# An adjacency kernel's loading stage: weights ahead of the adjacency in one queue, and one 8-bit mask per tile turned as 8-bit floats

**Profiler page.** The page is one execution under the profiler, slowest core; times in us unless marked ns, Lnnn a source line. Parts: engine busy times, 40 slices in busy tenths (PEclk is TensorE's granted clock), DMA queues, the critical chain, the costliest instruction groups (busy, mean ns, idle before and its releaser), DMA issues. The chain is left out here.

```text
span 1028.2 us, 22310 instructions
## 1 busy us (share of the span) xinstructions
PE 856.5 (83%) x8326; PEld 588.5 (57%) x8352; DVE 796.7 (77%) x1447; ACT 694.8 (68%) x885; POOL 195.7 (19%) x303
## 2 busy tenths in 40 slices
PE   2547799999968979357988995958999999999996
PEld 2436566666634757342555553624776677677675
DVE  3986778888844576667898876668999999999991
ACT  3976667666642010343777886537999999999995
POOL 1005100000044993500211002010111211211111
PEclk9557999999989999785999998987999999999999
DMA  8910000000000000000000002693000000000000
GB/s 339 412 66 1 1 1 1 1 0 1 1 11 1 2 1 1 1 1 1 1 1 2 1 1 83 173 256 73 13 12 10 20 10 10 11 20 10 11 23 13
DMA packets 24928, 40.97 MB, mean 40 GB/s; under 512 B 2080, under 2 KB 21792, under 8 KB 22816
## 3 DMA queue, kind: packets, MB, share of 16 engines
q1 hardware_dynamic: 20272, 35.92, 11.0%
q10 hardware_dynamic: 4592, 4.20, 1.2%
HBM read 31.72 MB, written 8.39 MB: 39 GB/s over the span
## 5 line engine op out<-in xcount | busy, mean ns | idle before, releaser
L1568 ACT ACTIVATE arena<-arena,row_min 128x2048 fp8e4<-128x2048 f32 x128 | 257.8, 2015 | 15.0 <-DVE row_min L1544 15.0
L1484 PE MATMUL psum<-arena 128*128 128x512 f16 x512 | 157.5, 394 | 27.8 <-DVE row_min L1544 16.9
L1544 DVE CUSTOM_DVE_ANT_0 arena<-psum,arena 128x1024 f32<-128x1024 f32 x128 | 156.4, 1224 | 20.3 <-ACT arena L1568 10.3
L1544 DVE CUSTOM_DVE_ANT_0 arena<-psum,arena,row_min 128x1024 f32<-128x1024 f32 x128 | 162.4, 1279 | 1.0 <-PE psum L1484 1.0
L1497 PEld LDWEIGHTS psum<-byte_bit,arena 128*128 128x128 fp8e4 x2048 | 124.3, 99 | 44.2 <-issue 24.9
L1497 PE MATMUL psum<-byte_bit,arena 128*128 128x128 bf16 x2048 | 137.1, 220 | 7.2 <-ACT arena L1576 7.1
L619 PE MATMUL psum<-arena 128*128 128x512 f16 (+1 forms) x384 | 92.9, 379 | 2.4 <-POOLq L146 2.4
L1507 PEld LDWEIGHTS psum<-arena 128*128 128x128 fp8e4 x2048 | 76.2, 98 | 20.5
L380 POOL TENSOR_SCALAR arena<-arena,cols 128x256 f32<-128x256 f32 x56 | 30.3, 559 | 302.3 <-DVE cols L358 302.3
L1576 ACT ACTIVATE arena<-psum 128x512 int32<-128x512 f32 x128 | 77.7, 607 | 14.4 <-PE psum L1497 14.4
L1507 PE MATMUL psum<-arena 128*128 128x64 f16 x2048 | 81.0, 193 | 0.0
(11 more groups left out here) (228 smaller groups left out, 1673.0 us busy)
## 6 DMA issues: line engine op xcount, KB each, us to landing
arena<-adj SPq DMA_DIRECT2D x16, 1024.0 KB, 8.3
qk_rows<-arena SPq DMA_DIRECT2D x16, 256.0 KB, 4.2
arena<-qk_rows SPq DMA_DIRECT2D x12, 256.0 KB, 5.8
arena<-qk_rows SPq DMA_DIRECT2D x4, 768.0 KB, 13.0
arena<-x ACTq DMA_DIRECT2D x1, 2048.0 KB, 28.7
x_save<-arena SPq DMA_DIRECT2D x1, 2048.0 KB, 6.9
arena<-qk_rows SPq DMA_DIRECT2D x16, 128.0 KB, 5.2
arena<-x_save SPq DMA_DIRECT2D x16, 128.0 KB, 2.0
```

The lines of the kernel that those rows point to most:

```text
L1484: last = pe.matmul(psum[:, 2 * buf + c, :], q4[:, h, bass.ds(n * P, P)], k4[:, h, HB * q + CH * c:HB * q + CH * c + CH], start=True, stop= ...
L1544: dve.tensor_tensor_reduce(ms[h % 4][:, q], psum[:, 2 * buf:2 * buf + 2, :].rearrange("p a b -> p (a b)"), m3[par][:, HB * q:HB * q + HB], ...
L1568: act.activation(picks[:, h].rearrange("p (a b) -> p a b", a=2), ms[h % 4], ACT.Sign, bias=row_min[:, 1, h:h + 1], scale=-1.0, saturate=Fa ...
```

**Old kernel.**

- median of 3 runs: 1030.82 us (1027.48 to 1030.83)
- the profiled execution, and its span: 1029.84 us, 1028.2 us
- busy in the whole span: PE, DVE, ACT, POOL: 83%, 77%, 68%, 19%
- stretch from 0 to 73.4 us: the loading stage
- ScalarE's 8-bit copies of even tiles (L224): 8, 15.3 us busy, 1911 ns each
- VectorE's 8-bit masks of odd tiles (L252): 8, 9.8 us busy, 1221 ns each
- copies of the adjacency: 16 of 1024 KB, median 8.3 us from issue to landing
- copy of x: 1 of 2048 KB, 28.7 us from issue to landing
- granted TensorE clock, 20 to 30, 30 to 60, 60 to 80, 80 to 90 us: 1.00, 0.50, 0.50, 0.94 of full

**Computes.**

```python
h = maximum(layernorm(x), 0); x = x + L0(h, adj)   # cosine-similarity attention, masked softmax
h = maximum(layernorm(x), 0); x = x + L1(h, adj)   # mean of the first 64 neighbours, two linear maps
h = maximum(layernorm(x), 0); x = x + L2(adj, h)   # additive attention, masked softmax, elu
h = maximum(layernorm(x), 0); x = x + L3(h, adj)   # 8 heads, hard choice of the row's maximum
# L0..L2 mask with adj > 0 in a turned layout, L3 with  attn + where(adj > 0, 0, -inf)
```

**Modification.** The weights go into SyncE's queue ahead of the adjacency, and x after tile 7; only the small vectors stay on ScalarE's queue. VectorE makes one mask per tile, in 8 bits, with the value 64 for "no edge". TensorE reads these bytes as 8-bit floats (64 is the pattern of 2.0) as the stationary operand of a product with the BF16 identity, into F32 in PSUM, four banks a tile; ScalarE scales it out to `no_edge_T`. The separate 8-bit copies and the BF16 mask tiles are gone. ScalarE loads its square-root table at the start of the stage. The weight work begins before the first mask, and the row statistics stand in fours between the last four masks. The reading of the mask in the last layer is scaled by 1/64. The loops over tiles are unrolled.

```diff
+MASK_U8 = 64
         def load_sync(sp):
-            with sp.Fori(0, T // 4) as i:
-                for b in range(4):
-                    sp.wait_ge(bb_ok, i * 4 + b + 1)
...
-                    sp.dma_start(adjb[b], adj_t[:, bass.ds(i * 4 + b, 1), :]).then_inc(adj_ld[b], 16)
-
-        def load_weights(eng):
             for i, w in enumerate(weights):
-                eng.dma_start(wraw[:, i], w.rearrange("(k p) o -> p k o", p=P)).then_inc(w_ld, 16)
+                sp.dma_start(wraw[:, i], w.rearrange("(k p) o -> p k o", p=P)).then_inc(w_ld, 16)
+            for n in range(T):
+                if n >= 4:
+                    sp.wait_ge(m_ok, n - 3)
+                sp.dma_start(adjb[n % 4], adj_t[:, n:n + 1, :]).then_inc(adj_ld[n % 4], 16)
+                if n == 7:
+                    sp.dma_start(xs, x_t).then_inc(x_ld, 16)
+
+        def load_small(eng):
...
-            eng.dma_start(xs, x_t).then_inc(x_ld, 16)
 
         def load_tensor(pe):
             pe.wait_ge(consts_ok, 3)
...
-                    for j in range(T):
-                        last = pe.transpose(tp(b, BF16)[:, P * j:P * j + P], bb[b][:, P * j:P * j + P], ident[:])
-                    last.then_inc(tp_ok, 1)
+            for n in range(T):
+                pe.wait_ge(m_ok, n + 1)
+                if n >= 2:
+                    pe.wait_ge(mt_ok, n - 1)
+                rows = no_edge[:, n].bitcast(F8)
+                for j in range(T):
+                    last = pe.matmul(psum[:, 4 * (n % 2) + j // TC, P * (j % TC):P * (j % TC) + P], rows[:, P * j:P * j + P],
+                                     ident[:], start=True, stop=True)
+                last.then_inc(tp_ok, 1)
 
         def load_scalar(act):
-            load_weights(act)
...
-                        act.activation(no_edge[:, bass.ds(i * 4 + b, 1), :].rearrange("p a j -> p (a j)"), bb[0],
-                                       ACT.Copy).then_inc(m_ok, 1)
...
+            load_small(act)
+            act.wait_ge(consts_ok, 1)
+            sqrt_table(act)
+            for n in range(T):
+                act.wait_ge(tp_ok, n + 1)
+                act.activation(no_edge_T[:, :, P * n:P * n + P],
+                               psum[:, 4 * (n % 2):4 * (n % 2) + 4, :].rearrange("p a (j i) -> p (a j) i", i=P),
+                               ACT.Copy, scale=NEG / 2.0).then_inc(mt_ok, 1)
 
             def mask_tiles(first, last):
 
                 for n in range(first, last):
-                    i, b = n // 4, n % 4
-                    dve.wait_ge(adj_ld[b], i * 16 + 16)
-                    dve.wait_ge(tp_ok, n + 1)
-                    if b % 2 == 0:
-                        dve.wait_ge(m_ok, i * 2 + b // 2 + 1)
-                    else:
-                        dve.tensor_scalar(no_edge[:, n], adjb[b], 0, None, ALU.is_le).then_inc(m_odd, 1)
-                    dve.tensor_scalar(bb[b % 2], adjb[b], 0, None, ALU.is_le).then_inc(bb_ok, 1)
-            mask_tiles(0, 4)
+                    dve.wait_ge(adj_ld[n % 4], 16 * (n // 4 + 1))
+                    dve.tensor_scalar(no_edge[:, n], adjb[n % 4], 0, MASK_U8, ALU.is_le, ALU.mult).then_inc(m_ok, 1)
             dve.wait_ge(w_ld, 16 * 14)
             step(dve.tensor_reduce(wmax[:, 0:7], ...
-            mask_tiles(4, 6)
+            mask_tiles(0, 1)
...
-            mask_tiles(6, 8)
+            mask_tiles(1, 4)
             dve.wait_ge(wall_ok, 1)
...
-            mask_tiles(8, 10)
+            mask_tiles(4, 6)
             split_weights(((W0, ws0), (WNB, ws1[:, :, :, 0:D])))
-            mask_tiles(10, 12)
+            mask_tiles(6, 7)
             split_weights(((WLINE, ws1[:, :, :, D:]), (W2, ws2[:, :, :, 0:D])))
-            mask_tiles(12, 14)
-            split_weights(((WQ, wsq), (WK, wsk), (WV, wsv)))
+            mask_tiles(7, 9)
+            split_weights(((WQ, wsq), (WK, wsk)))
+            mask_tiles(9, 10)
+            split_weights(((WV, wsv),))
...
-            mask_tiles(14, 16)
-            dve.wait_ge(bb_ok, T + 4)
+            mask_tiles(10, 12)
+            dve.wait_ge(x_ld, 16)
+            for n in range(12, T):
+                for t in range(4 * (n - 12), 4 * (n - 12) + 4):
+                    row_stats(dve, fronts[0], t)
+                mask_tiles(n, n + 1)
+            dve.wait_ge(m_ok, T)
...
-            dve.wait_ge(x_ld, 16)
-            for t in range(T):
-                row_stats(dve, fronts[0], t)
...
-                nc.gpsimd.tensor_scalar(m3[par], no_edge[:, m], -NEG,
+                nc.gpsimd.tensor_scalar(m3[par], no_edge[:, m], -NEG / MASK_U8,
                                         sc[:, 7:8], ALU.mult, ALU.add).then_inc(m3_ok, 1)
```

More of the change, by code:

```diff
@@ L155, in adjacency_net @@
         adjb = [at(o, [N], I32) for o in (A_UB, A_XB, A_R3 + 8192, A_G)]
-        bb = [at(A_R3 + 4096 * b, [N], BF16) for b in range(2)]
         diag_save = at(A_D, [T, P], U8)
@@ L161, in adjacency_net @@
         consts_ok, wmax_ok, wall_ok = sem("consts_ok"), sem("weight_max"), sem("weight_max_all")
-        bb_ok, m_ok, tp_ok, mt_ok = sem("mask_tile"), sem("mask_kept"), sem("mask_turned"), sem("mask_T_kept")
-        wp, m_odd = sem("weight_prep"), sem("mask_kept_odd")
+        m_ok, tp_ok, mt_ok = sem("mask_kept"), sem("mask_turned"), sem("mask_T_kept")
+        wp = sem("weight_prep")
         dg = sem("diagonal")
-        gate, gate_sp = sem("act_gate"), sem("sync_gate")
+        gate = sem("act_gate")
         def load_sync(sp):
-            with sp.Fori(0, T // 4) as i:
-                for b in range(4):
-                    sp.wait_ge(bb_ok, i * 4 + b + 1)
[L171 to L174, removed]
-                    sp.dma_start(adjb[b], adj_t[:, bass.ds(i * 4 + b, 1), :]).then_inc(adj_ld[b], 16)
-        def load_weights(eng):
-            for i, w in enumerate(weights):
-                eng.dma_start(wraw[:, i], w.rearrange("(k p) o -> p k o", p=P)).then_inc(w_ld, 16)
+            for i, w in enumerate(weights):
+                sp.dma_start(wraw[:, i], w.rearrange("(k p) o -> p k o", p=P)).then_inc(w_ld, 16)
[6 more added lines that the diff above has]
+        def load_small(eng):
             a = attn.rearrange("(a d) o -> (o a) d", a=2)
@@ L205, in load_tensor @@
             pe.wait_ge(consts_ok, 3)
[L206 to L210, removed]
-                    for j in range(T):
-                        last = pe.transpose(tp(b, BF16)[:, P * j:P * j + P], bb[b][:, P * j:P * j + P], ident[:])
-                    last.then_inc(tp_ok, 1)
-        def load_scalar(act):
-            load_weights(act)
[L217 to L220, removed]
-                    if b % 2 == 0:
-                        act.wait_ge(bb_ok, i * 4 + b + 5)
-                        act.sem_inc(gate, 1)
-                        act.activation(no_edge[:, bass.ds(i * 4 + b, 1), :].rearrange("p a j -> p (a j)"), bb[0],
-                                       ACT.Copy).then_inc(m_ok, 1)
[L226 to L230, removed]
+            for n in range(T):
[7 more added lines that the diff above has]
+                last.then_inc(tp_ok, 1)
+        def load_scalar(act):
+            load_small(act)
[6 more added lines that the diff above has]
+                               ACT.Copy, scale=NEG / 2.0).then_inc(mt_ok, 1)
         def load_vector(dve):
@@ L238, in step @@
                 dve.wait_ge(wp, count[0])
-            dve.sem_inc(bb_ok, 4)
-            dve.sem_inc(m_odd, 2)
             def mask_tiles(first, last):
                 for n in range(first, last):
-                    i, b = n // 4, n % 4
-                    dve.wait_ge(adj_ld[b], i * 16 + 16)
-                    dve.wait_ge(tp_ok, n + 1)
-                    if b % 2 == 0:
-                        dve.wait_ge(m_ok, i * 2 + b // 2 + 1)
-                    else:
-                        dve.tensor_scalar(no_edge[:, n], adjb[b], 0, None, ALU.is_le).then_inc(m_odd, 1)
-                    dve.tensor_scalar(bb[b % 2], adjb[b], 0, None, ALU.is_le).then_inc(bb_ok, 1)
-            mask_tiles(0, 4)
+                    dve.wait_ge(adj_ld[n % 4], 16 * (n // 4 + 1))
+                    dve.tensor_scalar(no_edge[:, n], adjb[n % 4], 0, MASK_U8, ALU.is_le, ALU.mult).then_inc(m_ok, 1)
             dve.wait_ge(w_ld, 16 * 14)
@@ L1672, in adjacency_net @@
         stages = [
-            dict(sync=load_sync, pool=load_pool, vector=load_vector, scalar=lambda e: (load_scalar(e), sqrt_table(e)),
+            dict(sync=load_sync, pool=load_pool, vector=load_vector, scalar=load_scalar,
                  tensor=load_tensor),
```

**Forecast.** The prediction took VectorE's work to end the loading stage, at about 73.4 us; 15 + 46 + 4 put the new end near 65 us, 8.5 us less, so 1022.3 us, between 1017 and 1028 us.

**After the run.** The kernel now needs 0.85% less time.

| | before | after |
|---|---|---|
| median of 20 runs each | 1030.82 us | 1022.07 us |
| ratio, 95% interval | | 0.9915 (0.9903 to 0.9927) |
| the profiled execution's span | 1028.2 us | 1022.5 us |
| VectorE's first instruction of the next stage | 73.59 us | 66.55 us |

The account below looks back on a forecast made before the run.

Parts of the forecast that it names:

- Work left for VectorE: Loading stage: eight of 24 masks leave VectorE, 9.1 us less, so about 46 us of its work are left.
- the mask with two operations might take 2.3 us: Strongest way to the other side: 2.3 us per mask instead of 1.22, 17 us more on VectorE, kernel at 1037 us.
- When VectorE starts: Start of the loading stage: VectorE begins with the weights, last small vector landing at 13 to 15 us; sum counts 15.
- some 5 us earlier: ScalarE's queue: without seven weights ahead, the last small vector, issued at 15.0 us before, goes some 5 us earlier.
- Waiting for copies: Loading stage: full buffers pause the copies 2 to 4 us, which costs VectorE perhaps a microsecond.
- The end of the copies near 56 us: Loading stage: after a pause of 2 to 4 us for full buffers, the copies end near 56 us.
- The last mask, its turn and its eviction: End of loading stage: behind the last mask stand one TensorE turn, about 2 us, and one eviction of 1.9 us.
- ScalarE's copies left out of the sum: Loading stage: ScalarE's copies and table loads go too, but ScalarE had slack, so they are not in the sum.
- What this stage saves the kernel saves: Everything after the loading stage stands behind a meeting of all engines, so its 8.5 us less is the kernel's too.

**Why the prediction was right.**

The time was forecast at 1022.3 us and measured at 1022.07. The mechanism was the right one: fewer masks, an earlier start, and the last tile's turn and eviction at the end. That the time was met within 0.3 us is luck. The start came 3.5 us earlier than counted and 5.2 us of waiting for copies were not in the sum, so the stage ended at 66.55 us against a forecast of 65; and the kernel gained 1.7 us more than the stage did. The saving in masks also held only together with the rest of the change.

- **The main cause.** VectorE works 9.3 us less in the loading stage, nearly all of it the eight masks that went (9.1 us), and the new order of copies and work lets it start at 11.5 us instead of 16.2 and keeps it from waiting the saving away. With the new mask but the old queues and the old order of work, the next stage began at 72.60 us instead of 73.59 and the kernel took 1031.18 us (ratio 1.0017, 1.0002 to 1.0033). With the new copy order but the old 24 masks, it began at 73.53 us and the kernel took 1030.65 us (1.0002, 0.9985 to 1.0019). With the whole change it began at 66.55 us, and with eight masks put back into that kernel at 72.31. So neither the mask nor the copy order gives the gain alone. No run has the new mask and the new copy order with VectorE's old order of work, so what starting on the weights ahead of the first mask is worth by itself is not shown.
- **Work and waits, run by run.** The work is the next stage's start less the waits that the profile lists, so the two add up by construction. What the runs show is that the work keeps its size, 55.2 to 55.8 us with 24 masks and 46.3 to 46.7 us with 16, and that only the waits move:

| kernel | next stage, us | VectorE waits, us | VectorE works, us |
|---|---|---|---|
| before | 73.59 | 18.0 | 55.6 |
| only the order of the copies changed | 73.53 | 17.7 | 55.8 |
| only the mask changed | 72.60 | 25.9 | 46.7 |
| after, with 24 masks | 72.31 | 17.1 | 55.2 |
| after, with the statistics last | 67.70 | 21.2 | 46.5 |
| after | 66.55 | 20.3 | 46.3 |
| after, with ScalarE's copies | 66.31 | 20.0 | 46.3 |
| after, with x behind tile 11 | 65.52 | 19.2 | 46.3 |

- **Work left for VectorE: right.** "About 46 us" was forecast, 46.3 measured. That the mask with two operations might take 2.3 us did not happen: it takes 1.22 us, as the one-operation 8-bit mask did. The forecast priced that way at 1037 us; its own 17 us on top of 1022.3 would have made it 1039. The Trainium skill ("VectorE: DVE Perf Modes", "What auto-detection actually checks") says that the engine takes the mode of an instruction by its operands: their width and step, whether they are in SBUF, and their dimensions. By that, two masks with the same operands run in the same mode, and the trace agrees.
- **When VectorE starts: mis-sized.** VectorE's work on the weights waits for the weights and for some small vectors. The last small vector was to land at 13 to 15 us; VectorE started at 11.5 us, released by the last weight. The forecast counted 15, so 3.5 us of gain were missed. It said "some 5 us earlier" for the issue of the last small vector; it was 10 us, from 15.0 to 5.0 us. Nor did it see that the time of the issue depends on what else is copied. With the weights left on ScalarE's queue, the order of work as before and the new mask in place, the last small vector was issued only at 24.4 us and landed at 30.3, and VectorE waited 14.4 us for it.
- **Waiting for copies: mis-sized the other way.** "Perhaps a microsecond" was forecast from full buffers, and the sum left it out; it was 5.2 us, 4.9 of them for tile 8, because the 2 MB of x stand ahead of it in the queue. With x queued behind tile 11 that wait vanished, 3.4 us for x took its place, and the stage ended at 65.52 us. The end of the copies near 56 us was right.
- **The last mask, its turn and its eviction: right.** About 4 us were forecast behind the last mask; from its end at 62.6 us to the next stage are 3.9 us. The turn took 1.89 us and the eviction 1.88. With the statistics put back behind the last mask this tail is hidden, but the masks then wait 4.6 us for their tiles and the stage ends at 67.70 us.
- **ScalarE's copies left out of the sum: right.** With its eight copies put back (30.05 us busy in the 35 from 20 to 55 us) the next stage began at 66.31 us. The reason given, that ScalarE had slack, fits the kernel after; in the kernel before ScalarE was busy 34.28 us of the same 35.
- **"What this stage saves the kernel saves": not exact.** The forecast had 8.5 us for both; the stage gave 7.04 in the profiled pair, whose spans differ by 5.7, and the medians show 8.75 (7.5 to 10.0 by the interval). The differences were not traced to a cause.

**What to carry to other kernels.**

Keep the account of one engine through a stage: what it works and what it waits for, each wait with its releaser. Less work on the engine that sets the end pays only if its data are there in time; here the new mask alone gave 1.0 us of the stage, the new copy order alone 0.1 us, and the whole change 7.0. Before forecasting a start time, see who releases the engine's first instruction: an instruction queue that is still issuing copies can hold it as well as a copy can, and when that gate goes the copies themselves meet differently.

**What the runs showed of the hardware.**

- Beside a queue in full flow, the other queue's smaller copies land late. With the new mask and the seven weights (256 KB each) on ScalarE's queue beside the adjacency, the weights landed 8.2 to 23.4 us after issue; ahead of the adjacency in SyncE's queue, 4.6 to 6.5 us. The adjacency's copies (1 MB each) did not suffer: a median of 7.9 us in the first case, 9.1 us in the second. Issuing four 0.1 KB copies took ScalarE's queue 8.24 us in the first case and 3.20 us in the second. The Trainium skill ("DMA: Bandwidth & Descriptors", "Queues, rings and completion order") says that each of the 16 DMA engines takes turns between the queues that have work, one packet at a time. In the profile of the first case the packets averaged 7.3 KB in SyncE's queue and 0.9 KB in ScalarE's. By the rule, a turn of SyncE's queue then moves about eight times the bytes; the landings agree with it, but no run here varied the row size.
- TensorE's granted clock halved within the stage, and the turn of a tile took no longer. After the change the clock was 1.00 to 31 us and mostly 0.50 behind that, the lower of its levels, 1.2 GHz; between 20 and 30 us TensorE had worked 7.0 us. With the new mask alone it stayed at 1.00 to 61 us, though TensorE worked 6.45 us between 30 and 40 us and 7.10 us between 40 and 50, so the work of ten microseconds does not by itself tell when the clock falls, and the cause stays open. In the kernel after, from the first block of a tile's turn to the start of its eviction were 1.90 us at 1.00 (tile 0) and 1.93 us at 0.50 (the last tile).
- The part behind the loading stage is not constant. With 24 masks in the kernel after, the next stage began 1.3 us earlier than before the change, yet the kernel took 5.3 us longer by the ratio (1.0051). Its profiled execution was the fastest of its five (1030.12 us, the others 1034.28 to 1036.33), so the trace does not show where. In the eight profiled executions the part from the next stage's start to the end of the span took 952.5 to 957.0 us. Between 20 and 45 us behind the stage's end the clock was 0.86 before, 0.73 after and 0.86 with the 24 masks, which does not explain the slower kernel. The other kernels keep together: three whose next stage began at 72.6 to 73.6 us took 1030.45 to 1031.18 us by their medians, four at 65.5 to 67.7 us took 1022.07 to 1024.95 us. Why the one with 24 masks does not fit stays open; a difference of two or three microseconds in the kernel's time should not be read as one of the stage.
